# Node masks of three scans read from PSUM in a graph-attention kernel

**Trace summary.** One profiled execution on the slowest core, in us unless ns is written; L12 is line 12 of the kernel. 1 busy time (PEld: TensorE's weight loads), 2 busy tenths in 40 slices (PEclk: granted clock), 3 DMA queues, 4 the chain that ended last, 5 costly groups with the idle time before them and its releaser, 6 DMA issues.

```text
span 1190.9 us, 18589 instructions
## 1 busy us (share of the span) xinstructions
PE 922.5 (77%) x5176; PEld 814.7 (68%) x5176; DVE 994.2 (83%) x1834; ACT 489.4 (41%) x849; POOL 819.5 (69%) x844
## 2 busy tenths in 40 slices
PE   7944577898787888778878878888867777777865
PEld 4523466787677777767767867777767677776765
DVE  3645787987898887899978999889888998899986
ACT  4643433444344444444434444444433343443311
POOL 0037777777777777777777777777777777777700
PEclk9975555555555555555555555555555555555555
DMA  9975666566566566656666556665655565555500
GB/s 315 359 256 171 178 194 193 171 178 180 161 189 180 157 189 186 179 159 176 184 184 182 163 165 183 184 182 168 181 173 158 154 172 169 162 164 143 159 14 13
DMA packets 120941, 209.24 MB, mean 176 GB/s; under 512 B 22797, under 2 KB 79498, under 8 KB 120606
## 3 DMA queue, kind: packets, MB, share of 16 engines
q0 software_dynamic: 37632, 102.81, 30.0%
q1 hardware_dynamic: 82194, 102.94, 28.5%
q10 hardware_dynamic: 1008, 2.25, 0.7%
HBM read 176.92 MB, written 30.99 MB: 175 GB/s over the span
## 4 chain that ended last, share of the span: by engine, by line
POOL 33%; issue 23%; DVE 18%; PE 13%; DMA 7%; ACT 2%; DVEq 1%; SPq 0%; POOLq 0%; ACTq 0%
POOL ring L1330 33%; PE pp L1465 5%; DMA ring<-KVtab,kvi 4%; PE pp L1423 3%; DVE pool L1213 3%; DVE av L1184 3%; PE pp L515 2%; DVE pool L1129 2%; DMA KVtab<-pool 2%; DVE Tt L1120 2%; DMA qwin<-Qfast 1%; DVE Mt L1226 1%; DVE pool L1250 1%; DVE LW L1151 1%; ACT pool L766 1%
## 5 line engine op out<-in xcount | busy, mean ns | idle before, releaser
L1330 POOL DMA_INDIRECT ring<-KVtab,kvi x784 | 816.7, 1042 | 311.2 <-issue 225.8
L1465 PE MATMUL pp<-ohn,av 128*128 128x32 f32 x1568 | 357.0, 392 | 75.1 <-DVE aggT L1088 70.8
L1465 PEld LDWEIGHTS pp<-ohn,av 128*128 128x128 f32 x1568 | 346.5, 325 | 96.0 <-DVE aggT L1088 94.5
L1423 PE MATMUL pp<-qwin,pool 128*128 128x128 bf16 x2352 | 280.1, 307 | 169.5 <-ACT pool L770 90.0
L1423 PEld LDWEIGHTS pp<-qwin,pool 128*128 128x128 bf16 x2352 | 244.6, 147 | 220.0 <-ACT pool L770 138.7
L1129 DVE TENSOR_TENSOR pool<-pp,ring 128x512 f32<-128x512 f32 x196 | 133.7, 682 | 120.8 <-issue 82.9
L788 ACT ACTIVATE Et<-pool 120x512 f32<-120x512 f32 (+1 forms) x66 | 41.7, 631 | 278.5 <-DVE pool L1109 278.5
L770 ACT ACTIVATE pool<-pool,one 128x512 bf16<-128x512 bf16 x196 | 141.4, 721 | 6.4
L766 ACT ACTIVATE pool<-rkb,npid 128x512 bf16<-128x512 bf16 x196 | 138.7, 708 | 8.0 <-DMA rkb<-Ktab 7.9
L1456 PEld LDWEIGHTS pp<-sel,pool 120*128 120x128 f32 (+1 forms) x536 | 130.9, 326 | 8.0 <-issue 6.2
L1184 DVE TENSOR_TENSOR av<-ring,pp 128x512 f32<-128x512 f32 x198 | 133.8, 679 | 0.1
(11 more groups left out here) (110 smaller groups left out, 693.5 us busy)
## 6 DMA issues: line engine op xcount, KB each, us to landing
rkb<-Ktab SPq DMA_DIRECT2D x196, 128.0 KB, 4.1
mk<-Mtab SPq DMA_DIRECT2D x201, 100.2 KB
qwin<-Qfast SPq DMA_DIRECT2D x196, 96.0 KB
KVtab<-pool SPq DMA_DIRECT2D x25, 640.0 KB, 5.1
ring<-KVtab,kvi POOLq DMA_INDIRECT x784
Qfast<-pool SPq DMA_DIRECT2D x21, 480.0 KB, 3.4
Qfast<-ring SPq DMA_DIRECT2D x4, 480.0 KB, 4.4
xs<-in_x_b SPq DMA_DIRECT2D x5, 320.0 KB, 4.4
```

Source lines behind the costliest of these rows:

```text
L1330: e.indirect_dma_start(kv[:, home(m), j, :], None, KV, bass.IndirectOffsetOnAxis(kvi[:, 4 * q + j:4 * q + j + 1], 0)).then_inc(kv_in[m % 6 ...
L1423: last = e.matmul(pp[2 + m % 2][:, j * C:(j + 1) * C], ohr[:, m % OR, j * C:(j + 1) * C], qwin[:, m % 2, k * C:(k + 1) * C], start=(k == 0 ...
L1465: last = e.matmul(to, av[:, f % AR, j * C:(j + 1) * C], ohn[:, f % AR, j, :], start=(j == 0), stop=(j == 3))
```

**Old kernel.**

- median of 3 runs: 1193.62 us
- profiled execution: 1192.66 us, span 1190.9 us
- busy (share of the span): PE 922.5 us (77%), VectorE 994.2 (83%), ScalarE 489.4 (41%), GpSimd 819.5 (69%)
- mean granted TensorE clock: 0.546
- chain that ended last, largest shares: GpSimd 33%, issue 23%, VectorE 18%, PE 13%, DMA 7%

**Reference program.**

```python
for r in range(5):                                   # edge types
    mask = edge_types == r
    logits = (q * k).sum(-1) / 4 + attn_bias[r]      # q from x[dst], k from x[src]
    masked = where(mask, logits, -1e9)
    max_v  = segment_max(masked, dst)
    exp_l  = where(mask, exp(masked - max_v[dst]), 0)
    attn   = exp_l / (segment_sum(exp_l, dst)[dst] + 1e-12)
    out   += segment_sum(attn[:, :, None] * v, dst)
# then: out projection, + x, layer norm, + x, layer norm
```

**Modification.** The two masks of an edge are stored side by side (`mk` [120, 3, 641, 2]), so that one 32-bit word holds both bf16 values. For windows 1 to 63 ScalarE copies 640 such words into two PSUM banks, and the backward scan, the sum scan and the total scan read their mask there, every second bf16. The forward scan and windows 0, 64, 65 read the masks in SBUF as before, now every second element. Kind 0 gets 2^-100 in place of 0. The two banks come from the second half of the turned logits and from the second bank of the weights: LT is now three banks, logits in the first, masks in the others. The last 64 logits of a window are kept in a small SBUF tile (`carry`), by ScalarE, for the next shift, which is therefore always split at the window's start. `back(n)` waits for the weights of window n-1 to be read, before it was n-2.

```diff
 def shift_runs(i):
-    return runs(i, *reach(i, "shift"), 0, 1024, 512)
+    return runs(i, *reach(i, "shift"), 0, 512)
...
-        LT = ps("LT", [128, 1024])
-        pp += [LT[:, 0:512], LT[:, 512:1024], ps("pp6", [128, 512]), ps("pp7", [128, 512])]
+        LT = ps("LT", [128, 1536])
+        pp += [LT[:, 0:512], LT[:, 512:1024], ps("pp6", [128, 512]), LT[:, 1024:1536]]
+        put = LT[0:GH, 512:1536].bitcast(BF16).rearrange("p (e k) -> p e k", k=2)
...
-        mk = sb("mk", [GH, MR, 2, MROW], BF16)
+        mk = sb("mk", [GH, MR, MROW, 2], BF16)
+        carry = sb("carry", [GH, 64])
...
         def turned_at(i, lo, hi):
-            p = (512 * i + lo) % 1024
-            return LT[0:GH, p:p + hi - lo]
+            return LT[0:GH, lo:hi] if lo >= 0 else carry[:, 64 + lo:64 + hi]
...
-            return mk[:, i % MR, kind, 128 + shift + lo:128 + shift + hi]
+            return mk[:, i % MR, 128 + shift + lo:128 + shift + hi, 1 - kind]
...
-            return pp[{64: 2, 65: 3, 66: 1}.get(n, 6 + n % 2)]
+            return pp[{64: 2, 65: 3, 66: 1}.get(n, 6)]
+
+        def backward_mask(i, lo, hi):
+            if i in PUT_M:                      # range(1, 64)
+                return put[:, 128 + lo:128 + hi, 1]
+            return mask_at(i, 0, lo, hi, 1)
+        ... (sum_mask and total_mask alike, from put[..., 0])
...
+            def keep_turned(i):                 # ScalarE, behind exp_shift(i)
+                e.activation(carry[:, :], LT[0:GH, 448:512], ACT.Copy).then_inc(carried, 1)
+
+            def put_masks(i):                   # ScalarE, behind keys(s + 2) of total step i-1
+                e.wait_ge(mask_in[i % MR], 48 * (i // MR + 1))
+                e.wait_ge(full_sum, TOTAL[i - 1])
+                e.activation(LT[0:GH, 512:1152], mk[:, i % MR, 1:641, :].rearrange("p e k -> p (e k)").bitcast(F32),
+                             ACT.Copy).then_inc(masks_put, 1)
...
-            e.tensor_scalar(mask[:, :, 0, 0:641], differ[:, :, 0:641], LOW, None, ALU.mult).then_inc(vset, 1)
+            e.tensor_scalar(mask[:, :, 0:641, 1], differ[:, :, 0:641], LOW, TINY, ALU.mult, ALU.add).then_inc(vset, 1)
...                                              # VectorE, before the shift and the backward scan
+                    if i >= 1:
+                        e.wait_ge(carried, i)
...
+                    if i in PUT_M:
+                        e.wait_ge(masks_put, i)
...                                              # PE, turn(i, n)
-                to = LT[0:GH, 512 * (i % 2):512 * (i % 2) + 4 * n].rearrange("p (n j) -> p n j", j=4)
+                first = 512 * (i - min(i, LASTW))
+                to = LT[0:GH, first:first + 4 * n].rearrange("p (n j) -> p n j", j=4)
...
+                    e.wait_ge(carried, min(i, LASTW))
+                if i > LASTW:
+                    e.wait_ge(full_sum, TOTAL[PUT_M[-1]])
...                                              # PE, back(n)
-                elif n >= 2:
-                    e.wait_ge(weighed, quads_until(n - 2))
+                else:
+                    e.wait_ge(weighed, quads_until(n - 1))
```

More of the change, by code:

```diff
@@ L24 @@
 LOW = -1.0e38
+TINY = 2.0 ** -100
 EPS = 1e-5
@@ L31 @@
 MR = 3
+PUT_M = range(1, 64)
 PF = 3
@@ L351, in build @@
         relk = early.take([2, 512], BF16, HQ)
-        mask = early.take([2, 2, MROW], BF16, HQ)
+        mask = early.take([2, MROW, 2], BF16, HQ)
         assert early.off <= POOL
@@ L485, in build @@
         mask_in, spread_out, kept, turned = sems("mask_in", MR), sem("spread_out"), sem("kept"), sem("turned")
+        masks_put, carried = sem("masks_put"), sem("carried")
         run_max, full_max, below, exped = sem("run_max"), sem("full_max"), sem("below"), sem("exped")
@@ L544, in mask_at, with sum_mask, total_mask @@
                 i, lo, hi = i + 1, lo - 512, hi - 512
-            return mk[:, i % MR, kind, 128 + shift + lo:128 + shift + hi]
+            return mk[:, i % MR, 128 + shift + lo:128 + shift + hi, 1 - kind]
         def bank_of(n):
-            return pp[{64: 2, 65: 3, 66: 1}.get(n, 6 + n % 2)]
+            return pp[{64: 2, 65: 3, 66: 1}.get(n, 6)]
[3 more added lines that the diff above has]
+            return mask_at(i, 0, lo, hi, 1)
+        def sum_mask(i, lo, hi):
+            if i in PUT_M:
+                return put[:, 127 + lo:127 + hi, 0]
+            return mask_at(i, 1, lo, hi, 0)
+        def total_mask(i, lo, hi):
+            if i in PUT_M:
+                return put[:, 128 + lo:128 + hi, 0]
+            return mask_at(i, 1, lo, hi, 1)
         def bank_in(s):
@@ L589, in sync_setup @@
                         e.dma_start(MT[c * HQ:(c + 1) * HQ, :],
-                                    mask[:, c, :, :].rearrange("p k e -> p (k e)")).then_inc(mt_stored, 16)
+                                    mask[:, c, :, :].rearrange("p e k -> p (e k)")).then_inc(mt_stored, 16)
                 for n, at in enumerate(PUT_Q):
@@ L669, in load_masks @@
                     q = STREAM * g + i
-                    e.dma_start(mk[g * R * H:(g + 1) * R * H, i % MR, :, :].rearrange("p k e -> p (k e)"),
+                    e.dma_start(mk[g * R * H:(g + 1) * R * H, i % MR, :, :].rearrange("p e k -> p (e k)"),
                                 MT[q:q + 1, :].partition_broadcast(R * H)).then_inc(mask_in[i % MR], 16)
@@ L823, in scalar_fast @@
                     exp_shift(plan.shift[s])
+                    if plan.shift[s] < LASTW:
+                        keep_turned(plan.shift[s])
                 if s in plan.total:
@@ L827, in scalar_fast @@
                     keys(s + 2)
+                if s in plan.total and plan.total[s] + 1 in PUT_M:
+                    put_masks(plan.total[s] + 1)
                 if s in plan.total:
@@ L845, in vector_setup @@
             e.wait_ge(vset, VSET["fd"])
-            e.tensor_tensor(mask[:, :, 1, 0:641], fd[:, :, 1:642], fd[:, :, 0:641], ALU.is_equal).then_inc(vset, 1)
+            e.tensor_tensor(mask[:, :, 0:641, 0], fd[:, :, 1:642], fd[:, :, 0:641], ALU.is_equal).then_inc(vset, 1)
             e.tensor_tensor(differ[:, :, 0:641], fd[:, :, 1:642], fd[:, :, 0:641], ALU.not_equal).then_inc(vset, 1)
             e.wait_ge(vset, VSET["differ"])
-            e.tensor_scalar(mask[:, :, 0, 0:641], differ[:, :, 0:641], LOW, None, ALU.mult).then_inc(vset, 1)
+            e.tensor_scalar(mask[:, :, 0:641, 1], differ[:, :, 0:641], LOW, TINY, ALU.mult, ALU.add).then_inc(vset, 1)
             e.wait_ge(typ_in, 16)
@@ L1120, in vector_fast @@
                         e.tensor_tensor_scan(
-                            Tt[:, a - base:b - base][:, ::-1], mask_at(i, 1, a, b, 1)[:, ::-1],
+                            Tt[:, a - base:b - base][:, ::-1], total_mask(i, a, b)[:, ::-1],
                             at_ring(Sb, i, a, b, 64)[:, ::-1], 0.0 if k == 0 else Tt[:, b - base:b - base + 1],
@@ L1226, in vector_fast @@
                         e.tensor_tensor_scan(
-                            Mt[:, a - base:b - base][:, ::-1], mask_at(i, 0, a, b, 1)[:, ::-1],
+                            Mt[:, a - base:b - base][:, ::-1], backward_mask(i, a, b)[:, ::-1],
                             at_ring(Fb, i, a, b, 0)[:, ::-1], LOW if k == 0 else Mt[:, b - base:b - base + 1],
@@ L1250, in vector_fast @@
                         e.tensor_tensor_scan(
-                            at_ring(Sb, i, a, b, 64), mask_at(i, 1, a, b, 0), Et[:, a - base:b - base],
+                            at_ring(Sb, i, a, b, 64), sum_mask(i, a, b), Et[:, a - base:b - base],
                             at_ring(Sb, i, a - 1, a, 64) if i or k else 0.0, ALU.mult, ALU.add).then_inc(run_sum, 1)
```

**Effect.** Change in run time: -4.4%.

| | before | after |
|---|---|---|
| median | 1192.45 us (4 runs, 1190.57 to 1196.05) | 1140.57 us (4 runs, 1139.82 to 1142.12) |
| ratio | | 0.9563, 95% interval 0.9537 to 0.9590 |
| span of the profiled execution | 1190.9 us | 1138.0 us |
| to the first gather / gathers / behind them | 76.3 / 1055.3 / 59.3 us | 76.7 / 997.0 / 64.3 us |
| stretch inside the gathers (beyond 0.947 us each, the first left out) | 70.2 us | 11.9 us |

The 52.9 us of span are 58.3 us less in the gathers, 5.0 us more behind them and 0.4 us more ahead. The gathers first: their group, their line, and GpSimd's last row, to set beside the earlier trace rows. Three views of the kernel after.

The account below looks back on a forecast made before the run. GpSimd's gathers, which never wait, were taken to bound the kernel. Profiled 1192.66 us - 57.0 (loop 1055.3 to 998.3) + 2 (VectorE late in the tail) = 1137.7, called 1138 us; range 1122 to 1160, chance 0.68.

Parts of the forecast that it names:

- What bounds: GpSimd's gathers set the pace and never wait for anybody: 1055.3 us of loop, to become 998.3 and still bind.
- Why gathers stretch: A gather needs something 0.19 us after start, denied while backward, sum or total scan runs: 66.0 of 70.2 us stretch.
- Other holds, 12 us: Gathers stretched by other VectorE instructions with two SBUF inputs (L1141, L1163, L1199): 12 us, from 4.2, bounds 3 and 29.
- random-phase sum: Upper bound for VectorE's L1141, L1163 and L1199 holding gathers if they start at random phase: about 29 us.
- Rival 2: The gathers stay held although the scans read their mask in PSUM: 1193 us, chance 0.08.
- Mask in PSUM at 0: The three scans on VectorE take no longer with masks in PSUM: 0, bounds 0.01 us gain and 0.69 us cost.
- Rival 3: Slower: the scans on VectorE pay for the PSUM mask, 0.69 us more each, about 1242 us; chance 0.12.
- ScalarE and the split: ScalarE's copies, under 1.4 us a window, and VectorE's extra shift piece, at most 8.9 us, all hidden.
- `back`, at nothing: On PE, `back(n)` waits for its own step's L1184, later in 43 windows, taking 62 of PE's 200 idle us.
- VectorE's lag, 2 us: In the last 200 us VectorE needs 190.8 against 189.2, falling 2 us behind, which the tail cannot win back.
- stay at 60: Sign that the forecast is right: the tail behind the last gather stays at 60 us.

Follow-up runs that it names:

- first experiment: Changed kernel, but the backward, sum and total scans read their mask in SBUF again, the rest of the change kept: 1196.47 us, ratio to before 1.0031.
- third: Changed kernel, but ScalarE also copies the turned logits of windows 0 to 64 to SBUF and the forward scan reads them there: 1163.61 us, ratio 0.9742.
- fourth: Changed kernel, but VectorE's multiplication takes gathered values from SBUF in place of the queries in PSUM as first input: 1156.19 us, ratio 0.9681.
- second profile: The changed kernel once more, nothing altered, side by side with two later kernels: 1141.62 us, ratio 0.9562.
- three profiles that have it: Two of the changed kernel (1140.57 and 1141.62 us), one of it with two weight banks in turn and the old `back(n)` wait from window 51 on (1138.61 us).

**Why the prediction was right.**

The time forecast was 1138, measured 1140.57, inside the range. On the profiled executions 1137.7 was forecast and 1139.8 measured: the gathers gave 1.3 us more than forecast, the tail took 3.0 us more, the stretch ahead of them 0.4. By its steps:

- *What bounds.* Right. GpSimd's own 1055.3 us became 997.0 (998.3 predicted), and the time followed it to 5 us.
- *Why gathers stretch.* Right, and shown from both sides: the holds come back with the operand (first experiment) and appear where there were none (third, fourth).
- *Other holds, 12 us.* The size was right (11.9, and 14.8 in the second profile), and by luck: the reason given for taking 12 between 3 and 29 was too weak to claim it. The two-input instructions hold as readily as the scans, only beyond their first 0.2 us, which the random-phase sum (29 us) left out. With each length shortened by 0.2 us that sum gives 5.5 + 5.8 + 0.5 = about 12 us, an estimate; the trace has 5.1, 3.3 and 1.5 us for the three lines, and 2 us at others.
- *The Trainium skill.* Its rule ("SBUF — State Buffer", section "Who interferes with whom") that two SBUF inputs contend with a GpSimd instruction that reads SBUF agrees with every run here: 69 of 71 looks held with two, 0 of 66 with one. The same section infers that a two-input tensor_tensor leaves descriptor writing alone. The gathers of these 69 looks were held all the same, but no run shows whether a gather waits to read its row numbers or to write descriptors, so that inference stays open. Rival 2 went too far when it drew from it that there should be no holds at all, and the 159 holds that it set against it stood at scans.
- *Mask in PSUM at 0.* Right: 1275 ns against 1278, 1356 against 1360. Rival 3 needed 0.44 us a scan.
- *ScalarE and the split.* Right: 0.688 and 0.205 us, and 284 ns.
- *`back`, at nothing.* Right in the loop, wrong in the tail. I had bounded it by the slack of the queries behind it on PE. PE's waits for L1223 in the kernel after, in the whole span and from 1073 us on:

```profile
PE pp L1501 <- DVE av L1223: 18.8, 22, 2.5
```

```profile
PE pp L1501 <- DVE av L1223: 2.5, 1, 2.5
```

So in the loop it is 16.3 us in place of the 62 that I had reckoned, and VectorE waits no longer for its queries than before. Whether the two waits for PE that grew come from it was not tested; no gather waited for them. But step 195 has two L1223, and there VectorE itself waits for `back`: 2.2 us that I did not see, because I looked for what stands behind the wait on PE and not for a step in which both ends of it lie.
- *VectorE's lag, 2 us.* It was 2.7. With the 2.2 this is why the tail, which was to "stay at 60", became 64.3.

**What to carry to other kernels.**

Where the engine that issues gathers never waits and its instructions have one tight duration with some longer, put each long one beside what the other engines run. A fixed distance to one instruction's end names a suspect, and moving one of its operands to another memory and back settles it. The sum of the excess is the most that can be had: here 66.0 us stood at the three scans and the gathers gave back 58.3. Moving one operand to PSUM paid here though the scans became no faster, and the copy cost ScalarE, which had the time, 0.69 us a window. When a wait is added, look also for a step in which both the waiter's result is used and the thing that it waits for is made.

**What the runs showed of the hardware that I had not expected.**

A two-input instruction holds a gather only from about 0.2 us after its own start: 0 of 37 looks before that, 69 of 71 behind it, in the fourth kernel. A held gather ends 0.75 to 0.76 us after a scan's end and 0.81 to 0.82 us after a plain two-input instruction's. If the look is at 0.19 us for both, a plain instruction lets go some 0.06 us behind its recorded end, an estimate from these distances; why, no run shows. Taking one holder away need not give its time back: with one of 4.2 to 5.1 us gone the stretch was 0.4 to 3.3 us shorter than in the three profiles that have it.
